# A transposing transfer in place of TensorE transposes for the FFN's input, and one packed transfer of small columns

### What is the reference?

```python
# attention part: a linear recurrence per head, 16 heads of 64
xn = layernorm(layernorm(x)) * ln_g + ln_b
w = sigmoid(xn @ Wx @ Ww + bw); k = xn @ Wk; v = xn @ Wv; r = sigmoid(xn @ Wr)
state = (1 - w_t)[..., None] * state + k_t[..., None] * v_t[..., None, :]   # for each token t
out_t = r_t @ state
u = x + layernorm(out @ Wo)
# FFN part, int32 weights dequantised in groups of 128 rows
h = layernorm(layernorm(u)) * gamma + beta
w1 = (q1 - 128) * s1;  w2 = (q2 - 128) * s2          # 1024 x 4096 and 4096 x 1024
z = silu(h @ w1 + b1) @ w2 + b2
y = u + layernorm(layernorm(u) + 0.5 * z)
```

### What does the change do?

ScalarE writes the second normalisation into two buffers in turn, and SyncE stores them token by token. TensorE's transposes (x2T) and VectorE's copies (x2f) of it are gone; the FFN's input is loaded by one transposing transfer (512 tokens x 1024 features, bf16) for each group in place of four plain ones. The bank tb is waited for accordingly. gamma, beta, bias columns and the identity for the transposes are packed by the host in one array of 128 x 128 floats, which is the first transfer that SyncE issues; before, ScalarE's queue loaded three of them and SyncE's three others.

```diff
@@ buffers
-    gcol, bcol = sb("gcol", [128, KSL], F32), sb("bcol", [128, KSL], F32)
-    g2col, b2col = sb("g2col", [128, KSL], F32), sb("b2col", [128, KSL], F32)
-    b1col = sb("b1col", [128, 32], F32)
+    colt = sb("colt", [128, 128], F32)
+    gcol, bcol, g2col, b2col = (colt[:, KSL * i:KSL * (i + 1)] for i in range(4))
+    b1col = colt[:, 32:64]
+    idn = colt[:, 64:128].bitcast(BF16)
-    idn = sb("idn", [128, 128], BF16)
-    xn2b = sb("xn2b", [128, D], BF16)
-    xn2f = [sb(f"xn2f{i}", [128, D], BF16) for i in range(2)]
+    xn2b = [sb(f"xn2b{i}", [128, D], BF16) for i in range(2)]
@@ SyncE
+        e.dma_start(out=colt[:, :], in_=cols).then_inc(d_c0, 16)
         x_load(0)
...
-        for dst, src in ((cU, c_U), (msk, c_MSK), (g2col, g2c), (b2col, b2c), (b1col, b1c)):
+        for dst, src in ((cU, c_U), (msk, c_MSK)):
...
-        e.wait_ge(s_x2f, c + 1)
+        e.wait_ge(s_x2, c + 1)
         e.dma_start(out=xn2_d[L * c:L * (c + 1), :],
-                    in_=xn2f[c % 2][:, :]).then_inc(d_n[c % 2], 16)
+                    in_=xn2b[c % 2][:, :]).then_inc(d_n[c % 2], 16)
...
     def fx_load(e, g):
-        for j in range(4):
-            c = 4 * g + j
-            e.dma_start(out=fxn2[g % 2][:, :].rearrange("q (s t) -> q s t", s=KSL)
-                        [:, :, 128 * j:128 * (j + 1)],
-                        in_=xn2_d[L * c:L * (c + 1), :].rearrange(
-                            "q (s t) -> q s t", s=KSL)).then_inc(d_fx[g % 2][j], 16)
+        e.dma_start_transpose(out=fxn2[g % 2][:, :].rearrange("q (k t) -> q k t", k=KSL),
+                              in_=xn2_d[512 * g:512 * (g + 1), :]).then_inc(d_fx[g % 2], 16)
@@ TensorE
     def tensor_kT(e, c):
-        if c:
-            e.wait_ge(s_x2f, c)
-        elif XT[c]:
+        if XT[c]:
             e.wait_ge(s_xnf, XT[c][0] + 1)
+        elif c:
+            e.wait_ge(s_S, c)
...
-        if s:
-            tensor_x2T(e, s - 1)
...
-                if N == NF + 10:
-                    tensor_x2T(e, NCH - 1)
@@ VectorE
-        vector_x2f(e, NCH - 1)
...
-        if s:
-            vector_x2f(e, s - 1)
@@ ScalarE
-        for dst, src in ((idn, c_ID), (gcol, gc), (bcol, bc)):
-            e.dma_start(out=dst[:, :], in_=src).then_inc(d_c0, 16)
...
-        if c:
-            e.wait_ge(s_tx2, c)
-        e.activation(out=xn2b[:, :].rearrange("q (j k r) -> q k j r", j=8, k=8),
+        if c >= 2:
+            e.wait_ge(d_n[c % 2], 16 * (c // 2))
+        e.activation(out=xn2b[c % 2][:, :].rearrange("q (j k r) -> q k j r", j=8, k=8),
```

More of the change, by code:

```diff
@@ L50, in build_constants @@
     msk = (np.arange(L)[:, None] <= np.arange(L)[None, :]).astype(np.float32)
-    return dict(c_U=U.astype(np.float16), c_MSK=msk.astype(ml_dtypes.bfloat16),
-                c_ID=np.eye(128, dtype=np.float32).astype(ml_dtypes.bfloat16))
+    return dict(c_U=U.astype(np.float16), c_MSK=msk.astype(ml_dtypes.bfloat16))
 PRE = [("K", i) for i in range(8)] + [("Z", i) for i in range(2)] + [("R", i) for i in range(4)]
@@ L101, in build @@
     x = din("x", [T, D])
-    gc, bc = din("gc", [128, KSL]), din("bc", [128, KSL])
-    g2c, b2c, b1c = din("g2c", [128, KSL]), din("b2c", [128, KSL]), din("b1c", [128, 32])
+    cols = din("cols", [128, 128])
     bw = din("bw", [D])
@@ L109, in build @@
     c_U = din("c_U", [L, NE], F16)
-    c_MSK, c_ID = din("c_MSK", [L, 128], BF16), din("c_ID", [128, 128], BF16)
+    c_MSK = din("c_MSK", [L, 128], BF16)
     out = nc.dram_tensor("out", [T, D], F32, kind="ExternalOutput").ap()
@@ L272, in build @@
                                                sem("s_b3"), sem("s_v3"), sem("s_p3"))
-    s_x2, s_tx2, s_x2f = sem("s_x2"), sem("s_tx2"), sem("s_x2f")
+    s_x2 = sem("s_x2")
     d_dqi = [sem(f"d_dqi{i}") for i in range(3)]
@@ L283, in build @@
     d_b2 = sem("d_b2")
-    d_fx = [[sem(f"d_fx{i}{j}") for j in range(4)] for i in range(2)]
+    d_fx = [sem(f"d_fx{i}") for i in range(2)]
     d_mi = [sem(f"d_mi{j}") for j in range(3)]
@@ L473, in sync_ffn @@
             e.wait_ge(d_n[b], 16 * 8)
-        e.wait_ge(s_tx2, NCH)
         for c in range(3):
@@ L500, in tensor_prog @@
     def tensor_prog(e):
-        e.wait_ge(d_c0, 48)
+        e.wait_ge(d_c0, 16)
         tensor_xT(e, 0)
@@ L616, in tensor_E @@
     def tensor_E(e, c, sl):
+        if c == 0 and sl == 0:
+            e.wait_ge(d_const, 32)
         if sl < 2:
@@ L685, in tensor_sadd @@
         ins.then_inc(s_sa, 1)
[L687 to L698, removed]
     def tensor_slot(e, s):
@@ L881, in vector_pe @@
     def vector_pe(e, c, hh):
+        if c == 0 and hh == 0:
+            e.wait_ge(d_const, 32)
         e.wait_ge(s_P, 2 * c + hh + 1)
@@ L935, in vector_u @@
                         op0=ALU.mult, op1=ALU.add).then_inc(s_v3, 1)
[L937 to L941, removed]
     def vector_dequant(e, t):
@@ L1019, in vector_fx @@
     def vector_fx(e, g):
-        for j in range(4):
-            e.wait_ge(d_fx[g % 2][j], 16 * (g // 2 + 1))
+        e.wait_ge(d_fx[g % 2], 16 * (g // 2 + 1))
         for k in range(KSL):
@@ L1360 @@
     base = dict(
-        gc=np.ascontiguousarray(np.reshape(L0_attn_ln_g, (KSL, 128)).T),
-        bc=np.ascontiguousarray(np.reshape(L0_attn_ln_b, (KSL, 128)).T),
+        cols=np.ascontiguousarray(np.concatenate([
+            np.reshape(L0_attn_ln_g, (KSL, 128)).T, np.reshape(L0_attn_ln_b, (KSL, 128)).T,
+            by_group(L0_ffn_ln_gamma), by_group(L0_ffn_ln_beta),
+            np.reshape(hidden(L0_ffn_fc1_bias), (32, 128)).T,
+            np.eye(128, dtype=np.float32).astype(ml_dtypes.bfloat16).view(np.float32)], axis=1)),
         bw=np.ascontiguousarray(L0_attn_bw),
@@ L1366 @@
         Wr=np.ascontiguousarray(L0_attn_Wr), Wo=np.ascontiguousarray(L0_attn_Wo),
-        g2c=by_group(L0_ffn_ln_gamma),
-        b2c=by_group(L0_ffn_ln_beta),
-        b1c=np.ascontiguousarray(np.reshape(hidden(L0_ffn_fc1_bias), (32, 128)).T),
         q1=hidden(np.ascontiguousarray(np.reshape(L0_ffn_fc1_q, (8, 8, 16, 4096)).transpose(
```

### What did one profiled run look like?

How to read it: one execution, slowest core, us unless ns; L and a number is a source line. 1 busy time by engine, 2 the same in 40 slices (tenths; PEclk the granted TensorE clock), 3 DMA queues, 4 the chain that set the end, 5 groups by cost and what they waited for, 6 DMA issues and landing times.

```text
span 938.8 us, 18369 instructions; the slowest of 8 cores (934.0 to 938.8 us)
## 1 busy us (share of the span) xinstructions
PE 881.6 (94%) x6204; PEld 470.5 (50%) x6280; DVE 441.4 (47%) x866; ACT 375.4 (40%) x604; POOL 261.9 (28%) x303
## 2 busy tenths in 40 slices
PE   2898879999999999999889999999999999999995
PEld 1645446666666666666444444444444444444442
DVE  4211688888888888777774253200331004300123
ACT  2327544665746565747443401233013321043111
POOL 3435133333333333222220034310242003420041
PEclk9799889999999999999799999999999999999999
DMA  8999754455554545458969962130123101210011
GB/s 247 310 291 299 212 172 147 166 172 172 160 159 165 181 158 158 158 180 261 295 221 309 320 200 90 45 90 1 45 76 85 20 1 46 90 45 0 1 68 45
DMA packets 57559, 137.61 MB, mean 147 GB/s; under 512 B 21978, under 2 KB 22106, under 8 KB 56316
## 3 DMA queue, kind: packets, MB, share of 16 engines
q1 hardware_dynamic: 56972, 136.25, 46.2%
q0 software_dynamic: 64, 0.13, 0.1%
q10 hardware_dynamic: 432, 0.04, 0.0%
HBM read 102.98 MB, written 33.69 MB: 146 GB/s over the span
## 4 chain that ended last, share of the span: by engine, by line
PE 77%; DVE 10%; issue 6%; DMA 3%; ACT 3%; DVEq 0%; POOL 0%; SPq 0%; ACTq 0%; POOLq 0%
PE pb L778 23%; PE up L744 15%; PE op L744 8%; PE pb L611 7%; PE pb L596 7%; PE pb L582 6%; DVE xn_fm L845 3%; DMA wsa<-Wk 3%; PE up L623 2%; PE pb L528 1%; DVE ktil L875 1%; DVE bn L925 1%; DVE xr L920 1%; PE up L638 1%; PE tb L696 1%
## 5 line engine op out<-in xcount | busy, mean ns | idle before, releaser
L778 PE MATMUL pb<-fw,fh 128*128 128x512 bf16 x1004 | 220.6, 379 | 1.1
L778 PEld LDWEIGHTS pb<-fw,fh 128*128 128x128 bf16 x1024 | 100.2, 98 | 120.8
L744 PE MATMUL up<-fxn,fw 128*128 128x512 bf16 x647 | 149.3, 379 | 0.9
L1037 DVE SCALAR_TENSOR_TENSOR ft<-pb,ft 128x512 f32<-128x512 f32 x32 | 22.1, 691 | 236.3 <-PE pb L778 232.1
L744 PEld LDWEIGHTS up<-fxn,fw 128*128 128x128 bf16 x664 | 64.9, 98 | 78.1
L1193 ACT ACTIVATE fh<-up,b1col 128x512 bf16<-128x512 f32 x83 | 57.1, 688 | 102.2 <-PE up L744 102.2
L1209 ACT ACTIVATE fo<-ft,rs 128x1024 f32<-128x1024 f32 (+1 forms) x17 | 20.1, 1188 | 181.6 <-POOL rs L1320 181.6
L1135 ACT ACTIVATE Eb<-up 128x454 bf16<-128x454 f32 x128 | 62.9, 546 | 40.5 <-PE up L623 40.5
L744 PE MATMUL op<-fxn,fw 128*128 128x512 bf16 x325 | 77.2, 379 | 0.2
L1310 POOL TENSOR_SCALAR rs<-mv 128x1 f32<-128x1 f32 x16 | 3.8, 237 | 239.5 <-DVE mv L1047 239.4
L596 PE MATMUL pb<-wM,xn_fm 128*128 128x512 bf16 x241 | 59.2, 386 | 2.0 <-ACT wM L1072 1.2
(11 more groups left out here) (112 smaller groups left out, 1184.2 us busy)
## 6 DMA issues: line engine op xcount, KB each, us to landing
dqi<-q SPq DMA_DIRECT2D x58, 512.0 KB, 5.3
w_d<-dqw SPq DMA_DIRECT2D x48, 256.0 KB, 2.8
xr<-x SPq DMA_DIRECT2D x16, 512.0 KB, 5.4
u_d<-xr SPq DMA_DIRECT2D x16, 512.0 KB, 6.0
fw<-w_d SPq DMA_DIRECT2D x4, 2048.0 KB, 12.6
fu<-u_d SPq DMA_DIRECT2D x16, 512.0 KB, 4.4
out<-fo SPq DMA_DIRECT2D x15, 512.0 KB, 2.9
xb<-x SPq DMA_DIRECT2D x14, 512.0 KB, 3.5
```

The costliest lines, as they stand in the source:

```text
L744: ins = e.matmul(bank, fw1[:, c0:c0 + 128], fx[:, 512 * k:512 * (k + 1)], start=(k == 0), stop=(k == KSL - 1), skip_group_check=True)
L778: ins = e.matmul(pb[i % 4], fh[:, 512 * k + 128 * j:512 * k + 128 * (j + 1)], fw2[:, D * k + 512 * hf:D * k + 512 * (hf + 1)], start=(k == ...
L1037: e.scalar_tensor_tensor(out=tl, in0=pb[i % 4], scalar=0.5, op0=ALU.mult, in1=tl, op1=ALU.add).then_inc(s_t, 1)
```

### How long did it take before?

| | before |
|---|---|
| time, median of 3 runs | 939.44 us (939.15 to 939.6) |
| time of the profiled execution | 940.37 us |
| span of its slowest core (6) | 938.8 us |
| spans of the 8 cores | 934.0 to 938.8 us |
| PE (TensorE matmul) busy | 881.6 us, 94% |
| DVE (VectorE) busy | 441.4 us, 47% |
| ACT (ScalarE) busy | 375.4 us, 40% |
| POOL (GpSimd) busy | 261.9 us, 28% |
| DMA | 57559 packets, 137.61 MB; 21978 packets under 512 B |

### Did it help?

New time over old: 0.992, so faster.

| | before | after |
|---|---|---|
| time, median of 4 runs each | 939.3 us | 931.41 us (931.02 to 932.55) |
| ratio | | 0.992, 95% interval 0.9902 to 0.9937 |
| span of the slowest core | 938.8 us | 929.5 us (core 7) |
| spans of the 8 cores | 934.0 to 938.8 us | 922.5 to 929.5 us |
| PE busy | 881.6 us | 875.4 us |

The kernel became 7.9 us faster. Runs in which the cores of one die or of both show a lower granted clock (0.95 against 0.98 in a run of 950.4 us) take longer and are left out, here and in the experiments. Where the time came from is read by stages. This table is worked out from the trace: the start of a slot is the first weight load of its first E matmul, and each figure is the median over the 8 cores (of the mean slot, where several slots stand in a row).

The account below looks back on a forecast made before the run. TensorE was taken to bound the attention part; 9.8 us of transposes plus 3.1 us of waits, 12.9 us, less 0.5 us at the start, gave 939.4 - 12.4 = 927.0 us, with 922 to 936 in 8 of 10 cases.

Parts of the forecast that it names:

- The direction and its cause: In the attention slots, TensorE bounds the kernel and loses eight transposes with their wait; faster by over 0.2% given 0.85.
- The sum per slot: Sixteen groups of TensorE transposes go, 0.61 us each, 9.8 us; their wait for VectorE's xn_fm goes, 3.1 us in 11 slots.
- the sum of transposes and waits: Over the slots and one FFN group, 9.8 us of transposes and 3.1 us of waits were all gain, 12.9 us.
- VectorE's copies were counted as nothing beyond the transposes: VectorE loses sixteen copies to xn2f, 0.68 us each, ahead of pev in later slots; no gain added beyond the transposes.
- The start was put 0.5 us later: At the start, a transfer now ahead of x in SyncE's queue costs 0.5 us, an estimate.
- The transposing load was given 25 us: Before the FFN, the first 1 MB transposing load has about 25 us; the other three have most of an FFN group each.
- the rival, a transfer slow enough to hold SyncE's queue: A transposing transfer of say 45 us delays the first FFN group some 20 us; time about 947 us; slower given 0.10.

### Why was the prediction right, and where its size was off?

The forecast was 927.0 us, 12.4 us faster, with a range of 922 to 936; measured were 931.41 us, 7.9 us faster. The direction and its cause were right: TensorE bounds the slots, and eight transposes with their wait leave each of them. Putting the transposes back into the changed kernel, with VectorE's copies left out, brought the ratio to before from 0.992 to 0.9969, so they carry about 4.6 us of the 7.9, 3.4 us of it in the K and R slots (slots filled with blocks of the K or of the R projection).

The sum per slot was right where TensorE alone sets the pace. Transposes and wait were put at 0.61 + 0.28 = 0.89 us for a slot (9.8 us over 16 groups, 3.1 us over 11 slots); the K slots went from 25.15 to 24.29 us, 0.86 us.

The step that was sized wrongly is the sum of transposes and waits, 12.9 us, taken as gain in every slot. It counted what TensorE was rid of, and did not ask which engine came next. In the R slots (whose blocks take ScalarE three activations each to evict, where a K block takes one) the gain was 0.1 us: five such slots give about 0.5 us where 4.5 were counted. This is the main cause of the shortfall. ScalarE works in order: it waits 1.0 us for GpSimd's nm (the shift of the normalisation), spends 1.24 us on xn2b, then evicts Z and R blocks, and only then the output yfm that TensorE's next product waits for. That path was as long as TensorE's own work, to within the time of the removed transposes: before, TensorE waited 0.6 us for yfm in all the slots together (core 6), after 7.4 us (core 7). With xn2b moved behind both yfm in ScalarE's order and nothing else changed, that wait fell to 0.3 us (core 1), the R slots to 24.30 us, slots 12 to 14 from 72.0 to 69.6 us, and the time to 925.4 us (ratio 0.9861). So what the removal lost was hidden behind one instruction of another engine.

VectorE's copies were counted as nothing beyond the transposes. That was too low: the kernel with the transposes in it and the copies out still ran at 0.9969 of before, some 2.9 us faster, while the packing alone (ratio 1.0007) and the form of the load (0.9915 against 0.992) changed nothing that could be measured. Its slots 0 to 2 took 77.1 us against 79.4, slots 12 to 14 72.2 against 73.1. Not all of this is the copies' doing: 0.8 us lie at the end, where the last store landed sooner for a reason that stays open. For the rest the traces speak for the copies. TensorE's waits for VectorE's pev (what its next product reads), ahead of which the copy stood, fell from 6.0 to 7.3 us by core to 3.5 to 5.0 us with the transposes in and the copies out. The second buffer of xn2b is the rival, but in the kernel before all 120 waits of ScalarE ahead of xn2b, over the 8 cores, end with GpSimd's nm and none with the transposes that free the single buffer. No run tried the two apart. This gain stands against the loss in the R slots; that the total came as near as it did owes something to luck.

The start was put 0.5 us later for the packed transfer ahead of x. The packing alone took 939.49 us against 939.04: no cost and no gain that can be told from the scatter.

The transposing load was given 25 us and costed as free; the rival, a transfer slow enough to hold SyncE's queue and cost about 20 us, did not come true. It did hold the queue, for 15.9 us in slot 14, but the four plain loads had held it for 13.5 us in the kernel before, so the change neither won nor lost much there: with the plain loads put back the changed kernel took 930.56 us against 931.41. The hold has a price in both: the transfers behind it go out in one bunch, a store of dequantised weights that follows them takes 8.9 us to land, VectorE waits for it (6.7 us on the slowest core), and TensorE waits as long before the first FFN block (6.9 us). With a first load that SyncE issues in 0.33 us that store landed in 5.3 us, VectorE waited 2.8 us on that core, and the kernel took 928.62 us (ratio 0.9867 against 0.992; before took 941.1 us beside it). When xn2b was moved, the wait before the first FFN block grew to 4.8 to 9.1 us by core and took back a part of that gain.

### What carries over to other kernels?

When work is taken from the engine that sets the pace, the gain ends where the next path becomes the longest; read for each kind of stage how far the other engines' chains lie behind, above all an in-order engine that waits for something in front of an eviction that the pacing engine needs. Place work whose result is needed late behind the evictions that are needed soon. A transfer that takes its queue long to issue holds back those behind it, which then go out together and land slowly; its cost is read at the next transfers of that queue and at who waits for them, not at its own consumer.

### What was not expected of the hardware?

The transposing transfer of 1 MB kept SyncE's queue busy for 7.8 to 8.2 us on core 7 (5.6 to 8.7 us over all cores) even in the FFN, and for 15.9 us in slot 14, behind a load of 2 MB; a plain transfer of 1 MB with runs of 8 KB kept it for 0.33 us at that same place. The four plain loads of the kernel before, with runs of 256 bytes, are not far from the transposing one: 13.5 us in slot 14 (core 6) and 4.5 to 7.1 us in the FFN (core 7). From issue to landing the transposing transfers took 10.0 to 19.5 us on core 7. The plain one in slot 14 landed after 16.9 us (core 4), so it was the issue that differed there, and the landing much less. The DMA engines were busy all the time that the transposing transfer held the queue (share 1.02 to 1.07 on core 7), in the FFN too.

The Trainium skill, page "Advanced Engine Details and Errata", section "X-Bar Transpose (TRN2)", says that transposing transfers are as fast as regular ones and expects 350 to 400 GB/s; for 1 MB that would be an estimate of about 3 us. The trace does not agree with the bandwidth: 1.05 MB in 10.0 us, the fastest landing on core 7, is 105 GB/s. Beside the four plain loads that it replaced the transposing transfer is about as fast, as the page says: on core 7 in the FFN, their 1 MB took 8.4 to 11.4 us from the first issue to the last landing, the transposing one 10.0 to 11.3 us.
